# Node stage of a two-layer graph kernel: row statistics used a step later, U and V in separate steps, small statistics operations spread between large ones

## The chip, the cores and the metric

The kernel runs on one core of a Trainium2 chip. The metric is device time in microseconds (us) of one execution. The kernel before ran three times; its median is 1549.8 us.

## What is computed

Inputs are 50000 nodes of 128 features and 12500 edges with their source, destination, two attributes and one of four types. Two graph layers follow one another, each with a residual and a layer normalisation:

```
x = _layernorm(x + gnn0(x, edge_index, edge_type))       # four-relation attention, mixed by a softmax over relations
x = _layernorm(x + gnn1(x, edge_attr, edge_index))       # message MLP, mean per destination, update MLP, LayerNorm with gamma, beta

msgs = relu(concat(x[src], x[dst], edge_attr) @ mW1 + mb1) @ mW2 + mb2
agg  = segment_sum(msgs, dst) / max(count, 1)
upd  = relu(concat(x, agg) @ uW1 + ub1) @ uW2 + ub2 + x
y    = (upd - mean) / sqrt(var + 1e-5) * gamma + beta
```

A node that no edge reaches needs neither attention nor messages: the whole of both layers is for it a chain of dense operations along its row. The kernel does that chain for all nodes in a first stage, the node stage, and later replaces the rows of the nodes that edges reach.

## The kernel before, in words

After a set-up of about 43 us come the node stage (to 652 us of the profile's span), a stage of scans for the softmax over edges, an edge stage for the first layer and one for the second. Only the node stage has its order changed; the last stage calls two of the helpers with new arguments that name the same buffers as before.

**Groups, steps, turns.** The 50000 rows are 98 groups of 512 rows (128 partitions by 4 rows). Every engine runs the same software pipeline by hand: a function `step(turn, k)` handles, for step number n = 4*turn + k, one part of the work of several groups at once. The part with offset d works on group n - d. The first 12 steps and the last 12 are unrolled; the 84 between them are a hardware loop of 21 turns of four steps. `behind` (line 26) turns an offset into a group number and a buffer slot; in the loop these are register values.

**Parts of a group, with the offset before.** Load of the rows by SP. Offset 0: PE transposes the rows (line 669), ACT copies them out of PSUM (729). Offset 1: PE computes x plus x times W_self, with the weights' columns centred so that rows have mean zero, into `pS` (653, 655); ACT squares and sums it for the first norm (717). Offset 2, called b: DVE scales `pS` by the reciprocal deviation and adds beta into `x1` (773); four instructions, one for each row. Offset 3: PE transposes `x1` (646), ACT copies it (711), PE multiplies by the first update matrix, called U (662), ACT applies the relu (724), PE multiplies by the second, called V (689, 691). Offset 4, called a: DVE adds `x1` into `v` (425) and takes its statistics (388), POOL multiplies by gamma into `w` (450). Offset 5, called c: DVE scales `w` and adds `x1`, in place (440), and takes the statistics of the result (388). Offset 6, called f: DVE computes the shift of the last norm (431), ACT writes scale times row plus shift into `o_out` (455), SP stores it.

**Statistics are batched.** A step's batch n holds the sums of the three norms that were taken in step n. Five small operations treat them: `batch_halves` (two DVE operations, lines 397 and 398), `batch_spread` (403), `batch_variance` (408), `batch_root` on ACT (414) and `batch_inverse` on DVE (420). The two buffers `mid` and `sd` are single, `mv` and `rs` have two slots by the parity of the step.

**Order on each engine in a step, before.** DVE: 425, 388 on v, 420 (of batch n-1), in k = 3 the edge logits' first operation (768), 773, 440, 431, in k = 3 the logits' second (783), 388 on w, 397, 398, 403, 408 (of batch n), in k = 3 the logits' third (797). Operations that read what the one before wrote wait on its semaphore. ACT: root (414), 711, 717, 724, 729, in k = 1 and 3 a copy of gathered edge rows (739), 455. PE: 646, 653 and 655, 662, 669, in k = 1 and 3 transposes of gathered edge rows (637), in k = 2 the logits' eight pairs of matmuls (682, 683), 689 and 691. POOL: 450 and two indirect gathers of edge rows (607), an index copy in every other step (601).

**SP's queue in a turn, before** (`turn_of`, line 572), each line waiting for what it moves: load x of the next turn, first half; keep the transposed source rows and destination rows of the edges (570); store `x1`, first half (566); store `o_out` of the previous turn, first half; load x, second half (554); store `x1`, second half; store `o_out`, second half.

**The two normalised writes.** `x1` and `o_out` have four group slots. ACT's copy into `e_t` waits until the rows that lie there have been kept. `w` has four slots, `v` two, `x1_t`, `hid_t` and `x_t` two; the PSUM banks `pT`, `pX`, `pU`, `pV` are single, `pS` has two.

## Time and profile before

| | |
|---|---|
| three runs | 1550.4, 1547.95, 1549.8 us |
| the profiled execution | 1547.57 us |
| span of its profile | 1544.7 us, so 2.9 us lie around it |
| busy over the span | DVE 81%, PE 70%, POOL 57%, ACT 53% |
| node stage | about 47 to 652 us; first full step starts at about 79.5 us |
| granted TensorE clock | full speed in the node stage until its last 15 us or so |

In the timeline, an x4 row merges four instructions: its start is that of the first and its length runs to the end of the last. A row that starts before the one above has ended overlaps it. Idle time stands in brackets with what ended it; "issue" means that nothing the profile shows was waited for. The profile leaves numbers out of names: `x` is also `x1`, `x_t` also `x1_t`, `bank` any PSUM bank.

### The profile page before, as it was taken

How to read it: one execution, taken by the hardware profiler on the slowest of the kernel's cores; microseconds unless marked ns; L12 is line 12 of the kernel's file. 1: busy time of each engine (PE TensorE's matmuls, PEld its weight loads, DVE VectorE, ACT ScalarE, POOL GpSimd, SP SyncE). 2: the span in 40 equal slices, each digit the busy share in tenths (PEclk: the TensorE clock that was granted, in tenths of full speed). 3: DMA queues.
4: the chain of work that ended last, by engine and by line, in shares of the span. 5: the costliest groups of instructions: out<-in, count | busy, mean ns of one | idle time of the engine just before them, and what ended most of it. 6: DMA issues, size and time to landing. Idle time of an engine off the chain costs nothing. (4 is left out here: it accounts for less than half of the span.)

```text
span 1544.7 us, 25958 instructions
## 1 busy us (share of the span) xinstructions
PE 1083.5 (70%) x6284; PEld 798.5 (52%) x6284; DVE 1247.6 (81%) x3956; ACT 825.7 (53%) x2229; POOL 886.9 (57%) x930
## 2 busy tenths in 40 slices
PE   0588887888888888311587778777776029999780
PEld 0476676666666766211464555545555016555550
DVE  3399999999999999899689988989988516777671
ACT  0488888788888888511056455555555013433331
POOL 1555555555555564100027777777777755777775
PEclk9999999999999999755599898998887559999995
DMA  2555455545554554310112222222221144444411
GB/s 62 155 186 181 165 186 173 183 170 173 193 177 156 189 177 160 108 28 2 48 48 80 74 67 68 69 87 74 67 68 43 34 116 132 129 126 127 126 45 35
DMA packets 94589, 173.47 MB, mean 112 GB/s; under 512 B 16086, under 2 KB 44539, under 8 KB 94534
## 3 DMA queue, kind: packets, MB, share of 16 engines
q1 hardware_dynamic: 77666, 141.12, 28.0%
q0 software_dynamic: 16256, 31.43, 7.4%
q8 instruction: 19, 0.31, 0.1%
q10 hardware_dynamic: 616, 0.35, 0.1%
q14 instruction: 32, 0.26, 0.1%
HBM read 90.16 MB, written 84.38 MB: 113 GB/s over the span
## 5 line engine op out<-in xcount | busy, mean ns | idle before, releaser
L450 POOL TENSOR_TENSOR n_w<-n_v,gamma_b 128x512 f32<-128x512 f32 x98 | 124.5, 1270 | 214.3 <-DVE n_v L425 214.3
L607 POOL DMA_INDIRECT e_rows<-in_x_dram,e_idx x200 | 197.8, 989 | 46.6 <-issue 36.1
L1241 POOL TENSOR_TENSOR ent<-ent 128x512 f32<-128x512 f32 x100 | 124.4, 1261 | 158.4 <-DVE ent L1138 156.4
L455 ACT ACTIVATE o_out<-n_w,n_nm,n_rs 128x128 f32<-128x128 f32 x392 | 161.4, 482 | 82.2 <-DVE n_nm L431 82.2
L1062 PE MATMUL bank<-w_rel,s_t 128*128 128x512 f32 x200 | 127.8, 749 | 84.2 <-DVE val L1129 74.7
L662 PE MATMUL bank<-x_t,w_u1x 128*128 128x512 f32 x196 | 109.5, 640 | 85.6 <-ACT x_t L711 85.6
L1257 POOL DMA_INDIRECT x_rows<-x_p,put_ix x100 | 114.3, 1143 | 27.8 <-issue 26.9
L1370 POOL DMA_INDIRECT xs_r<-x_rows,get_ix x100 | 102.3, 1023 | 28.3 <-issue 26.3
L1375 POOL DMA_INDIRECT out_dram<-o_e,out_ix x100 | 101.6, 1016 | 29.5 <-issue 27.7
L773 DVE SCALAR_TENSOR_TENSOR x<-bank,n_rs,beta_b 128x128 f32<-128x128 f32 x392 | 110.2, 344 | 10.2 <-DVE n_rs L420 9.1
L1220 DVE TENSOR_TENSOR_SCAN rel_t<-same_g,tails,bank 128x512 f32<-128x512 f32 x96 | 114.9, 1260 | 0.9 <-PE bank L1069 0.9
L1114 ACT COPY ent<-bank 128x408 f32<-128x408 f32 x100 | 49.8, 498 | 120.6 <-PE bank L1090 104.3
L440 DVE SCALAR_TENSOR_TENSOR n_w<-n_w,n_rs,x 128x128 f32<-128x128 f32 x392 | 111.2, 346 | 0.3
L717 ACT ACTIVATE squares<-bank 128x128 f32<-128x128 f32 x392 | 103.1, 281 | 8.9 <-PE bank L655 8.9
L655 PEld LDWEIGHTS bank<-w_self_id,x_t 128*128 128x128 f32 x784 | 103.8, 193 | 3.7
L691 PEld LDWEIGHTS bank<-w_u,hid_t 128*128 128x128 f32 x784 | 104.3, 194 | 2.5
L655 PE MATMUL bank<-w_self_id,x_t 128*128 128x128 f32 x784 | 104.2, 276 | 0.0
L691 PE MATMUL bank<-w_u,hid_t 128*128 128x128 f32 x784 | 104.0, 276 | 0.0
L1062 PEld LDWEIGHTS bank<-w_rel,s_t 128*128 128x128 f32 x200 | 38.9, 229 | 120.7 <-DVE val L1129 95.2
L1090 PE MATMUL bank<-w_cross,act_t 128*128 128x136 f32 x600 | 94.5, 294 | 9.0 <-ACT act_t L1121 4.5
L1069 PEld LDWEIGHTS bank<-ident,val 128*128 128x128 f32 x400 | 58.3, 169 | 63.6 <-issue 35.6
L1090 PEld LDWEIGHTS bank<-w_cross,act_t 128*128 128x128 f32 x600 | 78.1, 194 | 24.0 <-ACT ent L1114 14.9
(256 smaller groups left out, 3078.5 us busy)
## 6 DMA issues: line engine op xcount, KB each, us to landing
x_in<-in_x_dram SPq DMA_DIRECT2D x49, 512.0 KB
x_rows<-x SPq DMA_DIRECT2D x48, 512.0 KB, 3.0
out_dram<-o_out SPq DMA_DIRECT2D x48, 512.0 KB, 2.8
src_columns<-e_t SPq DMA_DIRECT2D x25, 256.0 KB
dst_columns<-e_t SPq DMA_DIRECT2D x25, 256.0 KB
s_t<-src_columns SPq DMA_DIRECT2D x25, 256.0 KB, 3.4
same_g<-same_run SPq DMA_DIRECT2D x25, 256.0 KB, 3.2
d_t<-dst_columns SPq DMA_DIRECT2D x25, 256.0 KB, 2.8
```

The lines of the kernel that those rows point to most:

```text
L440: ins = dve.scalar_tensor_tensor(w, w, B["rs"][:, slot, NORM2, j:j + 1], residual[:, j, :], ALU.mult, ALU.add)
L450: pool.tensor_tensor(B["w"][:, g.slot], B["v"][:, g.slot % 2], along(gamma_b), ALU.mult).then_inc(t_w, 1)
L455: ins = act.activation(out_rows[:, j, :], B["w"][:, g.slot, j, :], ACT.Identity, bias=B["nm"][:, g.slot % 2, j:j + 1], scale=B["rs"][:, sl ...
L607: pool.indirect_dma_start(e_rows[:, 4 * end + j, :], None, x[:, :], bass.IndirectOffsetOnAxis(ap=e_idx[:, 4 * end + j:4 * end + j + 1], ax ...
L655: ins = pe.matmul(to[:, j * F:(j + 1) * F], x_t[:, g.slot % 2, j * P:(j + 1) * P], w_self_id[:, :], start=False, stop=(j == QUAD - 1))
L691: ins = pe.matmul(pV[:, j * F:(j + 1) * F], hid_t[:, g.slot % 2, j * P:(j + 1) * P], w_u2[:, :], start=False, stop=(j == QUAD - 1))
L773: ins = dve.scalar_tensor_tensor(rows_of(x1, b)[:, j, :], pS[b.slot % 2][:, j * F:(j + 1) * F], B["rs"][:, old, NORM1, j:j + 1], beta_b[:, ...
L1062: pe.matmul(pXW[j % 2][:, :], s_t[:, g.slot, j * P:(j + 1) * P], w_rel[:, :], start=True, stop=True).then_inc(f_XW, 1)
L1090: ins = pe.matmul(pE[0][:, r * EB:(r + 1) * EB], act_t[:, r, j * P:(j + 1) * P], w_cross[:, :], start=(r == 0), stop=(r == 2), skip_group_ ...
L1220: dve.tensor_tensor_scan(rel_t[:, r, :], same_g[:, g.slot, :], pM[r][:, :], start, ALU.mult, ALU.add).then_inc(f_scan, 1)
L1241: pool.tensor_tensor(dest, en[:, :, a, 0:F], en[:, :, b, 0:F], ALU.add).then_inc(done, 1)
L1257: pool.indirect_dma_start(x1_dram[:, :], bass.IndirectOffsetOnAxis(ap=put_ix[:, v.slot, j:j + 1], axis=0), x1_p[:, v.slot, j, :], None, bo ...
```

## The change

ADD, the offset of a, goes from 4 to 5; SCALE, of c, from 5 to 7; the shift f gets an offset of its own, 8; OUT, of ACT's last write, goes from 6 to 9. b goes from offset 2 to 3 (in the diff `at(turn, k, 3)` on DVE). U goes from offset 3 to 4 and V from 3 to 5, while the transposes of `x1` and ACT's copy of them stay at 3. b and c use the reciprocals of batch n-2 in place of n-1, and the shift those of n-1.

A new buffer `y_out` takes c's result, so that c no longer works in place and `w` is free once c has read it; ACT's last write reads `y_out`.

PE's order in a step becomes: V (689, 691), U (662), the transposes of x (669), edge rows, logits, the transposes of `x1` (646), the S matmuls (653, 655). ACT's becomes: the last write (455), root (414), the relu (724), the copy of x (729), edge copy (739), the copy of `x1` (711), the squares (717). The bodies of these blocks are otherwise the same, so the diff below leaves them out. POOL's order is the same. The last turn of SP's queue is one later, as the stores of `o_out` run two turns behind.

```diff
-        ADD, SCALE, OUT = 4, 5, 6
+        ADD, SCALE, SHIFT, OUT = 5, 7, 8, 9
...
-        def tail_scale(dve, g, n, slot, B, residual):
+        def tail_scale(dve, g, n, slot, B, residual, rows_out):
 
             dve.wait_ge(b_rs, n + 1)
             dve.wait_ge(t_w, g.n + 1)
             for j in range(QUAD):
-                w = B["w"][:, g.slot, j, :]
-                ins = dve.scalar_tensor_tensor(w, w, B["rs"][:, slot, NORM2, j:j + 1], residual[:, j, :],
+                ins = dve.scalar_tensor_tensor(rows_out[:, j, :], B["w"][:, g.slot, j, :], B["rs"][:, slot, NORM2, j:j + 1], residual[:, j, :],
                                                ALU.mult, ALU.add)
             ins.then_inc(t_y, 1)
...
-            need(pool, t_out, g.n - 3)
+            need(pool, t_y, g.n - 3)
...
+                        store(turn - 2, 0, o_out, out, t_out, s_out)
+                        load(turn + 1, 1)
+                        store(turn - 2, 1, o_out, out, t_out, s_out)
                         store(turn, 0, x1, x1_dram, c_x1, s_x1)
-                        store(turn - 1, 0, o_out, out, t_out, s_out)
-                        load(turn + 1, 1)
                         store(turn, 1, x1, x1_dram, c_x1, s_x1)
-                        store(turn - 1, 1, o_out, out, t_out, s_out)
...
-                    for turn in range(EG - 2, EG + 1):
+                    for turn in range(EG - 2, EG + 2):

...
-                        b, a, c, f = at(turn, k, 2), at(turn, k, ADD), at(turn, k, SCALE), at(turn, k, OUT)
+                        b, a, c, f = at(turn, k, 3), at(turn, k, ADD), at(turn, k, SCALE), at(turn, k, SHIFT)
                         n, slot, real = batch(turn, k)
-                        before, old, had = batch(turn, k, 1)
+                        last, last_slot, had = batch(turn, k, 1)
+                        used, used_slot, _ = batch(turn, k, 2)
 
 
                         logits = has_edges(turn) and k == 3
+                        if c.real:
+                            need(dve, t_out, c.n - 3)
+                            tail_scale(dve, c, used, used_slot, B, rows_of(x1, c), y_out[:, c.slot])
+                        if had:
+                            batch_spread(dve, last, last_slot, B)
+                        if b.real:
+                            dve.wait_ge(b_rs, used + 1)
+                            if c.real:
+                                dve.wait_ge(t_y, c.n + 1)
+                            need(dve, s_x1[b.slot // 2], 16 * b.turn)
+                            need(dve, c_X, b.n - 3)
+                            for j in range(QUAD):
+                                ins = dve.scalar_tensor_tensor(
+                                    rows_of(x1, b)[:, j, :], pS[b.slot % 2][:, j * F:(j + 1) * F],
+                                    B["rs"][:, used_slot, NORM1, j:j + 1], beta_b[:, :], ALU.mult, ALU.add)
+                            ins.then_inc(c_x1, 1)
+                        if had:
+                            batch_variance(dve, last, last_slot, B)
                         if a.real:
                             tail_add(dve, a, B, pV, c_V, a.n + 1, rows_of(x1, a))
+                        if c.real:
+                            if not b.real:
+                                dve.wait_ge(t_y, c.n + 1)
+                            stats(dve, y_out[:, c.slot], B["st"][:, slot, NORM3]).then_inc(b_st[NORM3], 1)
+                        if a.real:
                             dve.wait_ge(t_v, a.n + 1)
                             stats(dve, B["v"][:, a.slot % 2], B["st"][:, slot, NORM2]).then_inc(b_st[NORM2], 1)
-                        if had:
-
-                            need(dve, t_out, before - 6)
-                            batch_inverse(dve, before, old, B, slice(NORM1, NORM3 + 1))
-                            dve.wait_ge(b_rs, before + 1)
                         if logits:
                             dve.wait_ge(e_L, turn + 1)
                             dve.tensor_scalar(l_low[:, :], pL[:, 0:QUAD * RH], SLOPE, None, ALU.mult).then_inc(e_low, 1)
-                        if b.real:
-                            need(dve, s_x1[b.slot // 2], 16 * b.turn)
-                            need(dve, c_X, b.n - 3)
-                            for j in range(QUAD):
-                                ins = dve.scalar_tensor_tensor(
-                                    rows_of(x1, b)[:, j, :], pS[b.slot % 2][:, j * F:(j + 1) * F],
-                                    B["rs"][:, old, NORM1, j:j + 1], beta_b[:, :], ALU.mult, ALU.add)
-                            ins.then_inc(c_x1, 1)
-                        if c.real:
-                            tail_scale(dve, c, before, old, B, rows_of(x1, c))
-                        if f.real:
-                            tail_shift(dve, f, before, old, B)
+                        if had:
+
+                            need(dve, t_out, last - 7)
+                            batch_inverse(dve, last, last_slot, B, slice(NORM1, NORM3 + 1))
+                        if real:
+                            if c.real:
+                                dve.wait_ge(b_st[NORM3], c.n + 1)
+                            if a.real:
+                                dve.wait_ge(b_st[NORM2], a.n + 1)
+                            batch_halves(dve, n, slot, B)
                         if logits:
                             dve.wait_ge(e_low, turn + 1)
                             dve.tensor_tensor(l_leaky[:, :], pL[:, 0:QUAD * RH], l_low[:, :], ALU.max).then_inc(e_lk, 1)
-                        if c.real:
-                            dve.wait_ge(t_y, c.n + 1)
-                            stats(dve, B["w"][:, c.slot], B["st"][:, slot, NORM3]).then_inc(b_st[NORM3], 1)
-                        if real:
-                            if a.real:
-                                dve.wait_ge(b_st[NORM2], a.n + 1)
-                            if c.real:
-                                dve.wait_ge(b_st[NORM3], c.n + 1)
-                            batch_halves(dve, n, slot, B)
-                            batch_spread(dve, n, slot, B)
-                            batch_variance(dve, n, slot, B)
+                        if f.real:
+                            tail_shift(dve, f, last, last_slot, B)
                         if logits:
                             dve.wait_ge(e_lk, turn + 1)
                             dve.tensor_tensor(
```

## Rows read from the trace of the kernel before

**Rows 1.** Window of all full steps; columns: length, busy us and count by engine, clock, DMA share, GB/s
```profile
79.53:610.64 531.11, 443.76 (x3074) 363.85 (x3072) 493.25 (x2140) 437.42 (x1486) 301.26 (x314) 1.00 0.53 177
```
**Rows 2.** The same view, the four steps of one turn of the loop
```profile
303.30:309.00 5.70, 4.39 (x28) 3.37 (x28) 5.30 (x23) 3.96 (x15) 3.23 (x3) 1.00 0.63 207
309.00:314.57 5.57, 4.55 (x32) 3.81 (x32) 5.33 (x25) 5.06 (x18) 3.46 (x4) 1.00 0.29 106
314.57:320.31 5.74, 4.90 (x38) 4.16 (x37) 5.30 (x25) 4.60 (x17) 3.23 (x3) 1.00 0.83 271
320.31:326.96 6.65, 5.83 (x42) 4.78 (x40) 6.00 (x28) 5.80 (x20) 3.49 (x4) 1.00 0.37 131
sum 23.66, PE 19.67 PEld 16.12 DVE 21.92 ACT 19.43 POOL 13.41; mean PE 4.92 PEld 4.03 DVE 5.48 ACT 4.86 POOL 3.35
```
**Rows 3.** Waits from 200 to 500 us: who for whom, total us, times, longest
```profile
PE bank L662 <- ACT x_t L711: 46.7, 38, 1.7
...
DVE x L773 <- DVE n_rs L420: 5.4, 25, 0.2
...
DVE n_v L425 <- issue: 4.2, 13, 0.3
```
**Rows 4.** Timeline of DVE, one step of the loop (k = 0)
```profile
303.30 0.69 DVE L425 TENSOR_TENSOR n_v<-bank,x 128x512 f32<-128x512 f32 x1 [0.33 <-issue]
304.02 0.87 DVE L388 BATCH_NORM_STATS2 n_st<-n_v 128x6 f32<-128x128 f32 x4
304.81 0.21 DVE L420 RECIPROCAL n_rs<-n_sd 128x12 f32<-128x12 f32 x1
305.22 1.13 DVE L773 SCALAR_TENSOR_TENSOR x<-bank,n_rs,beta_b 128x128 f32<-128x128 f32 x4 [0.20 <-DVE n_rs L420]
306.26 1.13 DVE L440 SCALAR_TENSOR_TENSOR n_w<-n_w,n_rs,x 128x128 f32<-128x128 f32 x4
307.31 0.16 DVE L431 SCALAR_TENSOR_TENSOR n_nm<-n_mv,n_rs 128x4 f32<-128x4 f32 x1
307.43 0.87 DVE L388 BATCH_NORM_STATS2 n_st<-n_w 128x6 f32<-128x128 f32 x4
308.41 0.18 DVE L397 TENSOR_TENSOR n_mv<-n_st 128x16 f32<-128x16 f32 x1
308.50 0.17 DVE L398 TENSOR_TENSOR n_mid<-n_st 128x8 f32<-128x8 f32 x1
308.70 0.17 DVE L403 SCALAR_TENSOR_TENSOR n_mid<-n_mid 128x8 f32<-128x8 f32 x1
308.90 0.17 DVE L408 TENSOR_TENSOR n_mv<-n_mv,n_mid 128x8 f32<-128x8 f32 x1
```
**Rows 5.** Timeline of DVE, starts of two unrolled steps behind the loop
```profile
610.64 0.69 DVE L425 TENSOR_TENSOR n_v<-bank,x 128x512 f32<-128x512 f32 x1
...
616.16 0.69 DVE L425 TENSOR_TENSOR n_v<-bank,x 128x512 f32<-128x512 f32 x1
```
**Rows 6.** Timeline of SP's queue: a load and the keep behind it
```profile
315.91 0.35 SPq L554 DMA_DIRECT2D x_in<-in_x_dram  x1
316.46 0.33 SPq L570 DMA_DIRECT2D src_columns<-e_t  x1
```
**Rows 7.** The view of rows 1, over the burst that holds these transfers
```profile
314.90:321.00 6.10, 5.42 (x41) 4.83 (x42) 5.65 (x24) 4.96 (x18) 3.23 (x3) 1.00 0.83 280
```
**Rows 8.** DMA issues from 200 to 500 us: count, KB each, median us to landing
```profile
x_rows<-x SPq DMA_DIRECT2D x25, 512.0 KB, 3.0
...
e_rows<-in_x_dram,e_idx POOLq DMA_INDIRECT x101, 3.3
```
**Rows 9.** Timeline of DVE, first use of line 440
```profile
76.81 1.13 DVE L440 SCALAR_TENSOR_TENSOR n_w<-n_w,n_rs,x 128x128 f32<-128x128 f32 x4
```
**Rows 10.** Timeline near the stage's end: last full-width add, last output write
```profile
638.06 0.69 DVE L425 TENSOR_TENSOR n_v<-bank,x 128x512 f32<-128x512 f32 x1
...
647.75 1.65 ACT L455 ACTIVATE o_out<-n_w,n_nm,n_rs 128x128 f32<-128x128 f32 x4 [1.02 <-DVE n_nm L431]
```

More of the change, by code:

```diff
@@ L700, in step @@
                     def step(turn, k):
+                        g, (n, slot, _) = at(turn, k, OUT), batch(turn, k, 2)
+                        if g.real:
+                            need(act, s_out[g.slot // 2], 16 * g.turn)
+                            tail_out(act, g, slot, B, y_out[:, g.slot], rows_of(o_out, g))
                         n, slot, real = batch(turn, k, 1)
@@ L706, in step @@
                             batch_root(act, n, slot, B, slice(NORM1, NORM3 + 1))
[L707 to L720 removed]
+                        g = at(turn, k, 4)
                         if g.real:
@@ L739, in step @@
                             act.copy(e_t[:, end, :], pE[:, :]).then_inc(e_ts[end], 1)
-                        g, (n, slot, _) = at(turn, k, OUT), batch(turn, k, 1)
+                        g = at(turn, k, 3)
                         if g.real:
-                            need(act, s_out[g.slot // 2], 16 * g.turn)
-                            tail_out(act, g, slot, B, rows_of(o_out, g))
+                            act.wait_ge(c_X, g.n + 1)
+                            need(act, c_U, g.n - 1)
+                            act.copy(x1_t[:, g.slot % 2, :], pX[:, :]).then_inc(c_x1t, 1)
+                        g, (n, slot, _) = at(turn, k, 1), batch(turn, k)
+                        if g.real:
+                            act.wait_ge(c_S, g.n + 1)
+                            need(act, b_sq, g.n)
+                            for j in range(QUAD):
+                                ins = act.activation(squares[:, j, :], pS[g.slot % 2][:, j * F:(j + 1) * F], ACT.Square,
+                                                     accum_out=B["mv"][:, slot, NORM1, j, 1:2])
+                            ins.then_inc(b_sq, 1)
                     steps(act, step)
@@ L1446, in step @@
                             need(act, h_put[g.slot], 64 * g.turn)
-                            tail_out(act, late(g), slot, B2, o_e[:, g.slot])
+                            tail_out(act, late(g), slot, B2, B2["w"][:, g.slot], o_e[:, g.slot])
                         g = at(turn, k, TURN)
@@ L1501, in step @@
                             dve.wait_ge(h_R, c.n + 1)
-                            tail_scale(dve, late(c), before, old, B2, split(qR[c.slot % 2][:, :]))
+                            tail_scale(dve, late(c), before, old, B2, split(qR[c.slot % 2][:, :]), B2["w"][:, c.slot])
                         if m.real:
```

75 lines of the change are left out of this document (31 added, 44 removed).

## The prediction

> **What bounds the kernel now.** I read four views in this order. The busy times over the full steps of the node stage come first [rows 1]: of 531.11 us DVE is busy 493.25 (93%), PE 443.76, ACT 437.42, POOL 301.26, and the DMA engines have a share of 0.53. The 90 steps between those two starts take 5.90 us each. DVE is then the suspect, but its other 7% must be explained. The waits do that [rows 3]: PE waits for ACT's copy of `x1`, while DVE waits for no other engine in any long wait. It waits for its own reciprocal (5.4 us in 25 of some 51 steps) and at the loop's branch (4.2 us in 13). One turn shows the pattern [rows 2]: 5.70, 5.57, 5.74 and 6.65 us, the last with the edge logits and the branch, together 23.66, of which DVE is busy 21.92. One step in the timeline shows the rest [rows 4]: DVE's starts follow one another without a hole for another engine. So the node stage lasts as long as DVE's instructions and the waits between them, and only these count.
>
> Look at the starts, not the lengths. Operations that don't depend on one another overlap: 398 starts 0.09 after 397, which is 0.18 long; 420 starts 0.79 after the first of four 388 that last 0.87. Where one reads what the one before wrote, the overlap is gone and a semaphore is added: 403 starts 0.20 after 398, 397 starts 0.98 after 388.
>
> **DVE's step, before and after.** From start to start the step of rows 4 is 425 0.72, 388 0.79, 420 0.41, 773 1.04, 440 1.05, 431 0.12, 388 0.98, 397 0.09, 398 0.20, 403 0.20, 408 0.10: 5.70, up to 309.00 [rows 2, 4]. The change keeps every one of these instructions and orders them so:
> - 440 1.05. Then 403, whose input is a step old. 773 behind it must wait for the end of 440, since b now writes the slot of `x1` that c has just read: that end is 0.08 after 403's start, plus 0.04 for a semaphore (440 ends at 307.39, 388 starts at 307.43). 0.12.
> - 773 1.04, 408 0.10 (input a step old).
> - 425 0.61: the 0.72 less the 0.11 of its wait, as 388 on `y_out` doesn't depend on it. Then 388 0.79 and 388 0.79.
> - 420, behind which 397 waits for the last 388: 0.08 plus the 0.11 between 388's end and 397's start, 0.19.
> - 397 0.09, 398 0.10, 431 0.10, taken like 397: what they read is older than the instruction before.
>
> The sum is 4.98. The reciprocal's gap needs care. In 25 of 51 steps it is 0.2 us [rows 3], in the others I see none, so it isn't the reciprocal but what the sequencer does for a loop's register value before 773; behind the loop two starts are only 5.52 apart [rows 5]. I keep it in half the steps, now behind the wait for 440. So compare 5.70 with 5.15, and 5.52 with 4.98: about 0.55 a step. Logits and branch are taken as unchanged (the logits' operations also sit between others now; at most 0.1 a turn).
>
> **Both ends of that size.** Upwards: if the 0.17 of gap hides as well, 0.63 a step in half the steps, 0.59 on average. Downwards: the new order has a few more waits on loop values on DVE (for `t_out` before c, for `t_y` before b), and one such gap costs 0.2 [rows 3]; in every fourth step that is 0.05. I take 0.50 a step, nearer to the step's own sum than to the losses. There are 94 steps that hold a, b and c (numbers 7 to 100): 94 x 0.50 = 47 us.
>
> **What is costed at nothing, and its cover.** PE: the same matmuls, 19.67 us a turn beside DVE's 21.7 (23.66 - 2.0) [rows 2]. U and V now read what ACT wrote a step earlier, so the waits of rows 3 go; V is first in PE's step and a wants it 2.3 us into DVE's. ACT: 19.43 a turn. It now waits in mid-step for 408 (2.4 us into the step), and root is done at about 2.8, while 420 wants it at 4.5: 1.7 us of cover. POOL: 3.35 a step. Gamma follows a, which ends 3.0 into the step instead of 0.7, so both gathers go 2.3 us later; POOL is done by about 6.9, the last gather lands 3.3 after its issue [rows 8], by about 10, and PE wants the rows two steps on, after 10.2. Close, but PE has 2.0 us a turn to spare.
>
> **SP's queue.** The store of `x1`'s second half is now last in the turn, and b is an offset later, so load x (first half) and both keeps, which are behind it, are issued in step k = 2 instead of k = 1. The load is wanted two steps on. The keep of the source rows is tighter: ACT's copy into `e_t` in k = 3 waits for it. The store goes at 2.4 into the step; store, load and keep are 1.31 MB, at the 280 GB/s of such a burst [rows 6, 7] 4.7 us, plus 1.1 (512 KB take 1.9 at that rate and land after 3.0 [rows 8]): 8.2. ACT can't be there before 5.0 + 2.4 = 7.4. At worst 0.8 late, inside ACT's 1.7 of cover. `x1` and `o_out` are stored three steps before their slots are wanted, as against landings of 3 us.
>
> **Ends of the stage.** c starts two steps later. Before, DVE's first c is at 76.81 [rows 9]. In those two extra steps a and b still run, and DVE waits there for PE anyway, so I take +1.5 us, between 0 and two c's with their statistics, 4. At the other end 11.3 us pass from the last 425 to the end of the last write (638.06 to 649.40) [rows 10]. After: rest of that step 2.9, two steps with c alone at 3.2, the last batch and shift 1.3, the write 1.8, 12.4, so +1.
>
> **Sum.** 47 - 1.5 - 1 = 44.5 us. Against the profiled execution's own 1547.57 (span 1544.7 and 2.9 around it) that is 1503; the median of the runs is 2.2 above it: 1549.8 - 44.5 = 1505.
>
> **A rule that speaks against it.** Rows 4 show overlap of independent operations. The Trainium skill, "VectorE: DVE Perf Modes", section "The DRAIN you can't avoid", says that the next operation doesn't start until the pipeline has emptied and that a semaphore costs nothing extra. By that rule a new order would buy nothing of the 0.08 to 0.11 at each start; the trace disagrees for 397 and 398, and the same section allows earlier starts where nothing holds the next one.
>
> **The rivals.**
> 1. **No more overlap than before.** The holes go, but the new neighbours don't overlap. For it: I see the overlap only for a few pairs. Against: 398 behind 397, 440 behind 773, 420 behind 388 all show it [rows 4]. A turn then can't be below DVE's busy 21.92, plus the branch's 0.33 and twice 0.20 that stay: 22.65, a gain of 1.0 a turn or 0.25 a step: 94 x 0.25 = 24, less 2.5: 1528. 8%. This is also what the skill's rule gives.
> 2. **ACT takes over in its full steps.** Steps with an edge copy hold 5.06 to 5.80 us of ACT's work [rows 2], though part of that belongs to the step before. If two steps a turn last 0.3 longer than DVE's: 23.5 turns x 0.6 = 14 us back, 1519. Against: 19.43 a turn is below 21.7. 12%.
> 3. **Slower: SP's order.** The keep lands late, ACT stands before `e_t` and root behind it comes late for 420, once a turn. The cover left is 1.7 - 0.8 = 0.9. The gain is 4 x 0.50 = 2.0 a turn, so it decides from 2.9 us later than I work out (11.1 instead of 8.2). At 3.5 us: 0.6 x 23.5 = 14 above 1549.8 and 2.5 for the ends: 1566. For it: two loads and stores and both keeps now come together. Against: it would need half the burst's rate. 5%.
> 4. **The change doesn't do it:** the spread operations cost the same start to start wherever they are, and the sequencer's gaps grow: 1550. 3%.
>
> **The numbers.** The forecast holds with 70% (within 1492 to 1515), rival 1 with 8, rival 2 with 12, rival 3 with 5, rival 4 with 3; the last 2% are still larger gains. The range for 8 in 10 goes from 1492 (0.59 a step and better ends) up to 1522, past rival 2. Faster by over 0.2% (3 us, about what a measurement of this kernel can tell): 0.92; within: 0.03; slower: 0.05.
>
> **What would show it.** In the loop a turn of DVE near 21.7 us; 397 under 0.25 behind 420; 773 0.12 (or 0.3 in half the steps) behind 403; 388 about 0.61 behind 425; PE's waits for L711 gone; PE and ACT with short waits for DVE; the last write's end at about 605 us. Wrong it would be if DVE waits for PE's V, for ACT's root or for `t_w`, if 739 or 637 waits for a DMA, or if pairs that don't depend on one another start a full length apart.

## The result, and the profile after

The kernel after took 1505.6 us (median of four runs, 1504.56 to 1511.78), the kernel before beside it 1549.4 (1547.95 to 1550.4): a ratio of 0.9726, 95% interval 0.9699 to 0.9754, or 43.8 us less. The forecast was 1505. The profiled execution took 1505.36 us with a span of 1503.6. Engines are busy nearly the same over the span (DVE 81%, PE 72, POOL 59, ACT 54); what changed is how long DVE takes for its step.

Line numbers of after: 439 is c (before 440), 770 is b (773), 454 ACT's last write (455), 449 gamma (450), 735 the copy of `x1` (711), 741 the squares (717), 654 U, 645 and 647 V, 682 the transposes of `x1`, 689 and 691 S, 787, 800 and 805 the logits' operations on DVE. In the experiments lines behind 439 can move by a few.

First the windows of one turn, from one start of c to the next; the columns are those of [rows 1], and [rows 2] hold the turn of before.

```profile
301.88:307.21 5.33, 3.15 (x27) 2.83 (x25) 5.07 (x23) 3.90 (x15) 2.78 (x4) 1.00 0.59 222
307.21:312.27 5.06, 4.47 (x33) 3.63 (x32) 4.96 (x24) 4.26 (x14) 3.10 (x4) 1.00 0.11 26
312.27:317.38 5.11, 5.11 (x41) 4.51 (x41) 5.07 (x24) 4.51 (x18) 3.72 (x5) 1.00 0.46 147
317.38:323.70 6.32, 6.32 (x44) 4.96 (x44) 5.56 (x27) 6.05 (x26) 3.96 (x5) 1.00 0.94 331
sum 21.82, PE 19.05 PEld 15.94 DVE 20.66 ACT 18.73 POOL 13.55; mean PE 4.76 PEld 3.99 DVE 5.17 ACT 4.68 POOL 3.39
```

A turn went from 23.66 to 21.82 us. DVE's busy time in it fell too, from 21.92 to 20.66, with the same instructions: busy time counts the stretch in which two overlap only once. So more of them now overlap, and the idle time shrank from 1.74 to 1.16. The turn has less PE, ACT and POOL work than time. PE is busy throughout the windows of k = 2 and k = 3 (5.11 of 5.11 and 6.32 of 6.32 us), so only the waits can tell whether it holds DVE up.

The waits from 200 to 500 us (engine, line, for whom: total us, times, longest) answer to [rows 3]:

```profile
POOL n_w L449 <- DVE n_v L425: 88.9, 55, 2.4
PEld bank L682 <- DVE x L770: 36.9, 29, 2.4
PE bank L682 <- DVE x L770: 29.9, 21, 2.2
...
ACT n_sd L414 <- DVE n_mv L408: 26.0, 32, 1.4
...
DVE x L770 <- issue: 6.2, 28, 0.2
DVE y_out L439 <- issue: 6.1, 14, 0.4
```

PE, ACT and POOL wait for DVE, and DVE for none of them, PE included. In the unrolled kernel below, whose turn is shorter still (20.46 us on average), DVE doesn't wait for PE either. No run gave PE more work, so how much it has to spare is not shown. PE's 46.7 us of waiting for ACT's copy are gone. What DVE has left are its waits at the loop's branch (439, once a turn, 0.4) and before b (770, in 28 of some 55 steps, 0.2).

The timeline of DVE, the start of step k = 0 and all of k = 1, stands against [rows 4]:

```profile
301.88 1.15 DVE L439 SCALAR_TENSOR_TENSOR y_out<-n_w,n_rs,x 128x128 f32<-128x128 f32 x4 [0.43 <-issue]
302.96 0.15 DVE L403 SCALAR_TENSOR_TENSOR n_mid<-n_mid 128x8 f32<-128x8 f32 x1
303.34 1.12 DVE L770 SCALAR_TENSOR_TENSOR x<-bank,n_rs,beta_b 128x128 f32<-128x128 f32 x4 [0.23 <-issue]
...
307.21 1.14 DVE L439 SCALAR_TENSOR_TENSOR y_out<-n_w,n_rs,x 128x128 f32<-128x128 f32 x4
308.27 0.16 DVE L403 SCALAR_TENSOR_TENSOR n_mid<-n_mid 128x8 f32<-128x8 f32 x1
308.53 1.13 DVE L770 SCALAR_TENSOR_TENSOR x<-bank,n_rs,beta_b 128x128 f32<-128x128 f32 x4
309.57 0.16 DVE L408 TENSOR_TENSOR n_mv<-n_mv,n_mid 128x8 f32<-128x8 f32 x1
309.65 0.68 DVE L425 TENSOR_TENSOR n_v<-bank,x 128x512 f32<-128x512 f32 x1
310.25 0.86 DVE L388 BATCH_NORM_STATS2 n_st<-y_out 128x6 f32<-128x128 f32 x4
311.03 0.85 DVE L388 BATCH_NORM_STATS2 n_st<-n_v 128x6 f32<-128x128 f32 x4
311.80 0.20 DVE L420 RECIPROCAL n_rs<-n_sd 128x12 f32<-128x12 f32 x1
311.98 0.18 DVE L397 TENSOR_TENSOR n_mv<-n_st 128x16 f32<-128x16 f32 x1
312.08 0.17 DVE L398 TENSOR_TENSOR n_mid<-n_st 128x8 f32<-128x8 f32 x1
312.16 0.15 DVE L431 SCALAR_TENSOR_TENSOR n_nm<-n_mv,n_rs 128x4 f32<-128x4 f32 x1
312.27 1.14 DVE L439 SCALAR_TENSOR_TENSOR y_out<-n_w,n_rs,x 128x128 f32<-128x128 f32 x4
```

Read the starts. 403 and 408 are the two small operations that the change moved away from 398. 403 is 0.17 long and 0.20 behind 398 before; now it starts before c's last instruction has ended (308.27, that one ends at 308.35). 408 costs 0.08 between its start and 425's. 420 fills the wait of 397 for the last 388: from 388 to 397 it is 0.95 with 420 in between, where it was 0.98 with nothing. b can't overlap c, and pays for it: 0.26 behind 403 here, 0.38 in k = 0.

In the unrolled steps ahead of the loop the same order runs without these gaps. Two starts of c there, from the same view:

```profile
84.89 1.16 DVE L439 SCALAR_TENSOR_TENSOR y_out<-n_w,n_rs,x 128x128 f32<-128x128 f32 x4
85.97 0.15 DVE L403 SCALAR_TENSOR_TENSOR n_mid<-n_mid 128x8 f32<-128x8 f32 x1
86.14 1.13 DVE L770 SCALAR_TENSOR_TENSOR x<-bank,n_rs,beta_b 128x128 f32<-128x128 f32 x4
...
89.84 1.13 DVE L439 SCALAR_TENSOR_TENSOR y_out<-n_w,n_rs,x 128x128 f32<-128x128 f32 x4
```

4.95 us, where two starts were 5.52 apart [rows 5]. The last add and the last write of the stage answer to [rows 10]:

```profile
594.54 0.69 DVE L425 TENSOR_TENSOR n_v<-bank,x 128x512 f32<-128x512 f32 x1
...
604.98 1.65 ACT L454 ACTIVATE o_out<-y_out,n_nm,n_rs 128x128 f32<-128x128 f32 x4 [0.69 <-DVE n_nm L431]
```

**Where the 43 us are.** The last write starts 42.8 us sooner (647.75 to 604.98), the profiled executions differ by 42.2, and what follows the last write is no shorter (898.6 us to the end of the span, 897.0 before): all of it is the node stage. The loop gives 21 turns x 1.84 = 38.6; ten unrolled full steps 10 x 0.57 = 5.7; the first c is 1.4 later (78.18 against [rows 9]) and the tail from the last add to the end of the last write is 0.8 longer (12.1 against 11.3): 42.1. The sizes of a turn and a step in that sum are those of single ones. As a check on them, from the first c to the last full-width add it is 561.2 us before (76.81 to 638.06) and 516.4 after (78.18 to 594.54): 44.9 less, and with the ends 42.7.

### The profile page after: what moved, and what is told of

The parts are those of the page before. It is cut to its first block and busy times, and to the rows that moved or that the text cites. A ratio compares the mean times of both kernels' runs of the same rounds, so it can differ in the third digit from the quotient of the medians.

```text
span 1503.6 us, 26147 instructions
## 1 busy us (share of the span) xinstructions
PE 1079.0 (72%) x6284; PEld 806.0 (54%) x6284; DVE 1216.0 (81%) x3966; ACT 810.5 (54%) x2231; POOL 886.9 (59%) x930
## 3 DMA queue, kind: packets, MB, share of 16 engines
q1 hardware_dynamic: 77666, 141.12, 28.3%
## 5 line engine op out<-in xcount | busy, mean ns | idle before, releaser
L607 POOL DMA_INDIRECT e_rows<-in_x_dram,e_idx x200 | 197.2, 986 | 46.7 <-issue 35.5
L454 ACT ACTIVATE o_out<-y_out,n_nm,n_rs 128x128 f32<-128x128 f32 x392 | 163.2, 517 | 8.5 <-DVE n_nm L431 8.5
L439 DVE SCALAR_TENSOR_TENSOR y_out<-n_w,n_rs,x 128x128 f32<-128x128 f32 x392 | 112.1, 347 | 10.3 <-issue 8.7
L691 PEld LDWEIGHTS bank<-w_self_id,x_t 128*128 128x128 f32 x784 | 109.0, 201 | 4.2
L647 PEld LDWEIGHTS bank<-w_u,hid_t 128*128 128x128 f32 x784 | 108.3, 200 | 4.6
L691 PE MATMUL bank<-w_self_id,x_t 128*128 128x128 f32 x784 | 109.5, 285 | 0.0
L647 PE MATMUL bank<-w_u,hid_t 128*128 128x128 f32 x784 | 107.9, 283 | 0.0
L1070 PEld LDWEIGHTS bank<-w_rel,s_t 128*128 128x128 f32 x200 | 38.6, 228 | 121.5 <-DVE val L1137 95.8
L654 PE MATMUL bank<-x_t,w_u1x 128*128 128x512 f32 x196 | 101.0, 597 | 1.4 <-ACT x_t L735 1.4
L682 PE MATMUL bank<-ident,x 128*128 128x128 f32 x392 | 63.2, 284 | 52.2 <-DVE x L770 52.1
```

The lines of the kernel that those rows point to most:

```text
L439: ins = dve.scalar_tensor_tensor(rows_out[:, j, :], B["w"][:, g.slot, j, :], B["rs"][:, slot, NORM2, j:j + 1], residual[:, j, :], ALU.mult ...
L454: ins = act.activation(out_rows[:, j, :], rows_in[:, j, :], ACT.Identity, bias=B["nm"][:, g.slot % 2, j:j + 1], scale=B["rs"][:, slot, NOR ...
L607: pool.indirect_dma_start(e_rows[:, 4 * end + j, :], None, x[:, :], bass.IndirectOffsetOnAxis(ap=e_idx[:, 4 * end + j:4 * end + j + 1], ax ...
L647: ins = pe.matmul(pV[:, j * F:(j + 1) * F], hid_t[:, g.slot % 2, j * P:(j + 1) * P], w_u2[:, :], start=False, stop=(j == QUAD - 1))
L691: ins = pe.matmul(to[:, j * F:(j + 1) * F], x_t[:, g.slot % 2, j * P:(j + 1) * P], w_self_id[:, :], start=False, stop=(j == QUAD - 1))
L1070: pe.matmul(pXW[j % 2][:, :], s_t[:, g.slot, j * P:(j + 1) * P], w_rel[:, :], start=True, stop=True).then_inc(f_XW, 1)
```

## The experiments

Times are medians of four runs; the ratio to the kernel before, run beside them, has its 95% interval. An average over the loop's 84 steps is taken from the starts in DVE's timeline, from the first step of the loop to the first behind it. Between kernels, the parts outside the node stage differ by up to 8 us though their code is the same (from the last write's start to the end of the span it is 895 to 903 us), so a few us between two kernels are not the node stage; there I read DVE's turn, or the node stage alone.

### The two small operations put back

```diff
-                        if had:
-                            batch_spread(dve, last, last_slot, B)
...
-                        if had:
-                            batch_variance(dve, last, last_slot, B)
...
                             batch_halves(dve, n, slot, B)
+                            batch_spread(dve, n, slot, B)
+                            batch_variance(dve, n, slot, B)
```

> Only the place of two small operations is undone: 403 and 408 stand again right behind 398, on the batch of their own step; every offset stays. Theory (the spread of the small operations pays by removing two waits of DVE on itself): 398 to 403 and 403 to 408 are 0.20 us each again instead of one 0.10 and one 0.12 between large ones. Per step the pair costs 0.40 at its new place and gives back 0.10 at the old one (770 must wait for 439 with or without 403 between them: 1.17 to it instead of 1.05 plus 0.12, and 0.10 of 408), so +0.30 us less what is not seen, 98 steps: 20 to 29 us above the changed kernel's 1505.6, so 1526 to 1535. Rival (the gain came from the later statistics and from U and V, the spread is decoration): 1506 within 3 us.

Measured: 1542.3 us, ratio 0.9954 (0.9937 to 0.9971), 36.7 above the kernel after. The timeline of DVE:

```profile
303.81 0.17 DVE L398 TENSOR_TENSOR n_mid<-n_st 128x8 f32<-128x8 f32 x1
304.01 0.17 DVE L403 SCALAR_TENSOR_TENSOR n_mid<-n_mid 128x8 f32<-128x8 f32 x1
304.21 0.17 DVE L408 TENSOR_TENSOR n_mv<-n_mv,n_mid 128x8 f32<-128x8 f32 x1
304.30 0.16 DVE L431 SCALAR_TENSOR_TENSOR n_nm<-n_mv,n_rs 128x4 f32<-128x4 f32 x1
304.44 1.16 DVE L439 SCALAR_TENSOR_TENSOR y_out<-n_w,n_rs,x 128x128 f32<-128x128 f32 x4
305.69 1.12 DVE L768 SCALAR_TENSOR_TENSOR x<-bank,n_rs,beta_b 128x128 f32<-128x128 f32 x4
```

The chain 398, 403, 408 costs 0.20 twice again, as in [rows 4]. As expected, nothing comes back between c and b: on average over the loop's 84 steps b starts 1.36 us behind c here, without 403 between them, and 1.36 behind it in the kernel after, with 403. b waits for the end of c whatever stands between, so 403 there is free. The cost is still above the 20 to 29 us of the expectation: the average step of the loop is 0.36 us longer than after (a turn of 23.26 against 21.82), where at most 0.30 had been taken. More than four fifths of the change's gain (36.7 of 43.8) hang on these two operations. The other 7 us belong to the rest of the change together (the later use, U and V, the orders of PE, ACT and SP); no run separates them.

### The loop unrolled, after and before

```diff
-                with eng.Fori(3, EG - 1) as turn:
+                for turn in range(3, EG - 1):
...
-                    with sp.Fori(2, EG - 2) as turn:
+                    for turn in range(2, EG - 2):
```

The kernel after:

> The changed kernel with the node stage's loop written out on all engines and on SP's queue, so that every value that a wait compares with is a constant. Theory (21.82 us a turn in the loop against 4.93 to 4.95 a step ahead of it: about 1.5 us a turn is what the loop's register values and its branch cost DVE): a turn of 20.3 us, 21 turns x 1.5 = 31 us less, about 1474. Rival 1 (PE, 19.05 us busy a turn, becomes the bound and DVE begins to wait for it): a turn of 20.8 to 21.3, 1485 to 1495. Rival 2 (the straight code has to be fetched, which costs as much as the loop): 1500 to 1510.

The kernel before, with the same edit:

> The kernel before, with the same loop written out. Theory: its turns of 23.66 us become 22.63, as in the unrolled steps behind the loop (5.52, 5.53, 5.52, 6.06): 21 x 1.03 = 22 us less, about 1528. Then the change is worth 54 us between unrolled kernels and 44 between looped ones: the new order exposes 0.5 us a turn more of the loop's overhead. Rival (fetching straight code costs as much as the loop): 1545 to 1552.

Measured: after unrolled 1477.4 us (ratio 0.9539, 0.9524 to 0.9555), before unrolled 1529.8 (0.9868, 0.9852 to 0.9885). The loop's registers and branch cost 19.9 us before and 28.3 after: the change exposes 8.4 us more of them, 0.10 in each of the 84 steps. Without the loop the change is worth 52.4 us. Both theories held (1474 and 1528). The starts agree: an average turn goes from 23.65 to 22.71 us before and from 21.82 to 20.46 after, which is 19.6 and 28.5 us in 21 turns. One step of the unrolled kernels, from DVE's timeline, after and then before:

```profile
303.53 0.69 DVE L425 TENSOR_TENSOR n_v<-bank,x 128x512 f32<-128x512 f32 x1
...
308.50 0.68 DVE L425 TENSOR_TENSOR n_v<-bank,x 128x512 f32<-128x512 f32 x1
```

```profile
301.74 0.69 DVE L425 TENSOR_TENSOR n_v<-bank,x 128x512 f32<-128x512 f32 x1
...
307.30 0.69 DVE L425 TENSOR_TENSOR n_v<-bank,x 128x512 f32<-128x512 f32 x1
```

4.97 against 5.56; the next one before is 5.52, as in [rows 5].

### Several turns in the loop's body

```diff
-                with eng.Fori(3, EG - 1) as turn:
-                    for k in range(4):
-                        step(turn, k)
+                with eng.Fori(0, (EG - 4) // 3) as third:
+                    for m in range(3):
+                        for k in range(4):
+                            step(third * 3 + (3 + m), k)
```

> The changed kernel with three turns in the loop's body, on all engines and in SP's queue (7 passes in place of 21). The unrolled form saved 28 us of 21 turns, 1.34 a turn. Theory A (the branch is a third of it, 0.43 before 439 and 0.08 ahead of it; the rest, about 0.8 a turn, is the register arithmetic of the waits and stays): 14 branches fewer x 0.5 = 7 us, about 1499. Theory B (all of it is the branch and what has to be loaded behind it): two thirds of 28, 19 us, about 1487. Rival: the longer body costs more arithmetic: 1506 or more.

Measured: 1518.5 us (0.9794, 0.9776 to 0.9812), slower than the loop of one turn: neither theory held. The rival's number did (1506 or more), but not its reason, since nothing points at more arithmetic. Some of the later steps of the body run at the unrolled speed (335.82 to 340.79 from c to c, 4.97), but at each of the six branches back DVE stands still, for 3.4 to 5.1 us. From its waits, 200 to 500 us, and its timeline:

```profile
DVE y_out L439 <- issue: 16.1, 4, 4.7
```

```profile
308.78 1.14 DVE L439 SCALAR_TENSOR_TENSOR y_out<-n_w,n_rs,x 128x128 f32<-128x128 f32 x4 [3.66 <-issue]
```

The queue of instructions moved more as well. The rows of the DMA queues, of after and then of this kernel (packets, MB, share):

```profile
q14 instruction: 33, 0.27, 0.1%
```

```profile
q14 instruction: 72, 0.59, 0.1%
```

So I took the stop for a fetch of code that is no longer at hand when the branch goes back, and tried a body of two turns (ten passes, and one more turn unrolled):

```diff
-                with eng.Fori(3, EG - 1) as turn:
-                    for k in range(4):
-                        step(turn, k)
-                for turn in (EG - 1, EG, EG + 1):
+                with eng.Fori(0, (EG - 5) // 2) as pair:
+                    for m in range(2):
+                        for k in range(4):
+                            step(pair * 2 + (3 + m), k)
+                for turn in (EG - 2, EG - 1, EG, EG + 1):
```

> The changed kernel with two turns in the loop's body (10 passes, and one turn more written out). With three turns every branch cost DVE 3.7 to 5 us, but the later turns of a body ran at unrolled speed (4.97 a step). Theory A (that long stall comes when a body is too long for what the sequencer holds, and two turns already are): 10 x 4.5 us of stalls less 10 to 13 of arithmetic, about 1537, and more packets on the instruction queues, 72 with three turns against 33. Theory B (two turns still fit): no long stall, about 1493, packets as in the changed kernel.

Measured: 1499.9 us (0.9679, 0.9639 to 0.9718), 5.7 below after. The branch costs 0.44, as with one turn, there is no long stop, and that queue has 36 packets:

```profile
319.09 1.15 DVE L439 SCALAR_TENSOR_TENSOR y_out<-n_w,n_rs,x 128x128 f32<-128x128 f32 x4 [0.44 <-issue]
```

```profile
q14 instruction: 36, 0.29, 0.1%
```

Two turns take 42.78 us from branch to branch (319.09 to 361.87), 21.39 each. So theory B held for the stall, but not for the time: 1493 was expected. The node stage from its first load to its last write is 10.4 us shorter than after (551.6 against 562.0), and what follows it 4.1 longer. For this kernel the limit lies between eight and twelve steps in the body. That it is a limit of instructions at hand fits the packets and the fully unrolled kernel, which never jumps back: it moved 70 packets there and has no stops (from 100 to 560 us no wait of DVE is over 0.2). No run measured the fetch itself, and the rows don't say which engine that queue serves.

### Is it DVE, or ACT close behind?

One copy more on ACT in each step (128x512 from PSUM into a spare tile), and in another kernel one copy of 128x128 more on DVE:

```diff
+                            need(act, z_spare, g.n)
+                            act.copy(spare[:, :], pT[:, :]).then_inc(z_spare, 1)
                             act.copy(x_t[:, g.slot % 2, :], pT[:, :]).then_inc(c_xt, 1)
...
                             batch_variance(dve, last, last_slot, B)
+                            need(dve, z_spare, last)
+                            dve.tensor_copy(spare[:, :], beta_b[:, :]).then_inc(z_spare, 1)
```

> The changed kernel plus one more copy of 128x512 on ACT in every step (into a spare tile that nothing reads), 0.47 us of start to start, 1.9 a turn. Theory (DVE is the bound and ACT's spare time is real: its waits for 408 and for the squares are about 2.5 us a turn): at most 10 us more, 1506 to 1516. Rival (ACT is as much a bound as DVE, its waits being in the wrong steps): all of it shows, 24 turns x 1.9 = 45 us, 1551.

> The changed kernel plus one more copy of 128x128 on DVE in every step behind 408 (into a spare tile that nothing reads): a copy of that size starts 0.13 us ahead of the next one in the set-up's rows. Theory (DVE is still the bound): 98 x 0.13 to 0.2 = 13 to 20 us more, 1518 to 1526. Rival (PE or ACT is now the bound): 1506 within 4 us.

Measured: with more on ACT 1507.9 us (0.973, 0.9714 to 0.9747), with more on DVE 1522.7 (0.9837, 0.981 to 0.9864). The windows of one turn, first with more on ACT, then with more on DVE:

```profile
303.43:325.26 21.83, 19.34 (x138) 16.11 (x136) 20.66 (x95) 20.43 (x72) 13.57 (x15) 1.00 0.54 192
```

```profile
309.48:331.92 22.44, 19.25 (x140) 16.14 (x139) 21.18 (x99) 18.71 (x68) 13.54 (x15) 1.00 0.53 187
```

1.70 us more of ACT a turn leave the turn at 21.83; 0.52 more of DVE's busy time make it 22.44, 0.62 longer. Both theories held. DVE is the bound, and ACT has at least 1.7 us a turn to spare.

### SP's order, and U in the step of `x1`

The stores of `x1` put back in their old places among the others:

```diff
+                        store(turn, 0, x1, x1_dram, c_x1, s_x1)
                         store(turn - 2, 0, o_out, out, t_out, s_out)
                         load(turn + 1, 1)
-                        store(turn - 2, 1, o_out, out, t_out, s_out)
-                        store(turn, 0, x1, x1_dram, c_x1, s_x1)
                         store(turn, 1, x1, x1_dram, c_x1, s_x1)
+                        store(turn - 2, 1, o_out, out, t_out, s_out)
```

> Only the order of SP's queue in a turn is that of before: x1's stores ahead of o_out's, load and second halves as they were, o_out still two turns behind. Theory (DVE alone sets the length of a step, transfers are covered): no change, 1505.6 within 3 us, and no wait of ACT before the copy into e_t in either kernel. Rival (the burst behind the store of x1's second half costs the changed kernel some wait once a turn): faster by up to 5 us here if the order was at fault, or slower by as much if the new order is what avoids a wait.

Measured: 1510.7 us (0.9748, 0.9732 to 0.9765), 5.1 above after. ACT's last write now waits for the store of `o_out`:

```profile
ACT o_out L454 <- DMA out_dram<-o_out: 25.9, 28, 1.6
```

That is ahead of root, but DVE's turn stays 21.81 (303.88 to 325.69): the wait is covered. The node stage, from its first load to its last write, is 3.2 longer (565.2 against 562.0) and what follows it 2.3, so about 3 us lie in the stage outside the turn that I looked at. Of these 1.0 is in the loop (an average turn of 21.86 against 21.82) and 1.7 behind it. So 1505.6 within 3 was missed by 2, and the rival's up to 5 us is at most 3 in this stage. That is all the order may be worth.

Then U and the relu moved back into the step of the transposes of `x1`, U last in PE's step and the relu last in ACT's:

```diff
-                        g = at(turn, k, 4)
-                        if g.real:
-                            pe.wait_ge(c_x1t, g.n + 1)
...
+                        g = at(turn, k, 3)
+                        if g.real:
+                            pe.wait_ge(c_x1t, g.n + 1)
...
-                        g = at(turn, k, 4)
-                        if g.real:
-                            act.wait_ge(c_U, g.n + 1)
...
+                        g = at(turn, k, 3)
+                        if g.real:
+                            act.wait_ge(c_U, g.n + 1)
```

> The changed kernel with U back in the step of x1's transposes: PE's order V, T, edges, X, S, U and ACT's relu behind the squares; V and all DVE parts stay. Theory (a step of its own for U lets PE go on without waiting in mid-step for ACT's copy of x1): PE waits again for that copy, up to 0.3 to 0.8 us a step, and has only about 2.8 us a turn to spare, less in the steps with logits and edge rows; DVE begins to wait for V or for the sums in pS now and then: 5 to 25 us more, 1510 to 1530. Rival (DVE alone counts and U's step is free either way): 1506 within 3 us.

Measured: 1509.9 us (0.9742, 0.9722 to 0.9761), 4.3 above after, but DVE's turn is 21.82 (302.26 to 324.08), the same; the node stage is 2.0 longer (564.0 against 562.0), the rest 1.4. The time falls between the two expectations, and by DVE's turn the rival is the one that held. PE waits for ACT's copy of `x1` again, and DVE has no wait for PE or ACT:

```profile
PEld bank L693 <- ACT x_t L730: 16.1, 28, 0.8
```

A step of its own for U buys nothing that this kernel can use in the loop.

### Statistics used a step sooner

The kernel with 403 and 408 put back, and b, c and f at offsets 2, 6 and 7 with the reciprocals of the last batch; 420 stands first in DVE's step.

```diff
-        ADD, SCALE, SHIFT, OUT = 5, 7, 8, 9
+        ADD, SCALE, SHIFT, OUT = 5, 6, 7, 8
...
-                        used, used_slot, _ = batch(turn, k, 2)
+                        used, used_slot = last, last_slot
```

> The kernel e1_clustered (1542.3: small operations together, statistics a step later, U and V in steps of their own) with the last undone too: b, c, the shift and the last write use the statistics a step sooner (offsets 2, 6, 7, 8), so the reciprocal 420 must be DVE's first operation in a step; PE's and ACT's orders, V's step and a's place stay those of the changed kernel. Theory (the later use is what takes ACT's root out of DVE's way, and is needed for this order): 408, root and 420 now stand in one chain at the step's edge, at least 0.6 us of idle DVE a step and more where ACT is still busy with its last write: 98 x 0.6 = 59 us or more, 1600 or above. Rival (only the spread of the small operations mattered, as its 37 of 44 us say): 1542 within 10 us.

Measured: 1745.1 us (1.1273, 1.1237 to 1.1308), the theory's way (1600 or above) and far beyond 1600. Waits from 200 to 500 us:

```profile
ACT o_out L454 <- DVE n_nm L431: 112.7, 38, 3.6
...
DVE n_rs L420 <- ACT n_sd L414: 71.5, 38, 2.0
```

A ring takes the whole step, about 7.9 us: DVE's shift (431) at its end, ACT's last write (1.65) that waits for it, root behind that on ACT, 420 behind root, and the rest of DVE's step behind 420. In the kernel after this ring is cut, since 420 works on a batch that nothing needs before the next step. With ACT's last write first, the later use is what the order stands on. The kernel before, with root ahead of ACT's last write, used the statistics as soon without such a ring.

The other way round, the kernel before with V at offset 4 and first on PE, a at 5, c at 6 and ahead of b, the last write at 7:

```diff
-        ADD, SCALE, OUT = 4, 5, 6
+        ADD, SCALE, OUT = 5, 6, 7
...
+                        g = at(turn, k, 4)
+                        if g.real:
+                            pe.wait_ge(c_hid, g.n + 1)
+                            need(pe, t_v, g.n)
...
+                        if c.real:
+                            tail_scale(dve, c, before, old, B, rows_of(x1, c))
                         if b.real:
+                            if c.real:
+                                dve.wait_ge(t_y, c.n + 1)
...
-                        if c.real:
-                            tail_scale(dve, c, before, old, B, rows_of(x1, c))
```

> The kernel before with only V moved to a step of its own (V at offset 4 and first in PE's step, a at 5, c at 6, the last write at 7); statistics are used as before and stand together as before. Because a later c shares its slot of x1 with b, c now comes ahead of b and b waits for it. Theory (DVE never waited for PE, so more room for PE gives nothing, and b's wait for c costs 0.1 to 0.2 us a step): 1555 to 1570 against 1549.5. Rival (V's own step is where a part of the 44 us came from): 1540 or less.

Measured: 1655.4 us (1.0687, 1.0641 to 1.0732); both expectations were far off. Waits from 200 to 500 us:

```profile
ACT x_t L711 <- PE bank L655: 65.9, 25, 3.6
PE bank L645 <- DVE n_v L425: 59.2, 33, 3.3
```

The bank of V is single, so V waits until a of the same step has read it, and everything behind V on PE is late, then ACT behind PE, and at last DVE, whose 420 waits 38.7 us in all for ACT's root. In the kernel after V and a have the same offset, so that V waits only for the a of the step before. Too much moved in this run to price V's place by itself.

### One operation more between others

The unrolled kernel after, with the shift (431) moved from behind 398 to between 403 and b, a step later:

```diff
-                        b, a, c, f = at(turn, k, 3), at(turn, k, ADD), at(turn, k, SCALE), at(turn, k, SHIFT)
+                        b, a, c, f = at(turn, k, 3), at(turn, k, ADD), at(turn, k, SCALE), at(turn, k, OUT)
...
                             batch_spread(dve, last, last_slot, B)
+                        if f.real:
+                            tail_shift(dve, f, used, used_slot, B)
...
-                        if f.real:
-                            tail_shift(dve, f, last, last_slot, B)
```

> The unrolled form of the changed kernel (1477.4) with the shift operation 431 taken from the end of the step and put between 403 and 770 of the next, where DVE waits about 0.09 us for the end of 439 anyway. Theory: 0.08 to 0.1 less a step on DVE, 98 steps: 8 to 10 us, 1468. Rival (ACT's last write then starts 1.2 us later in the step, so that root, U and the copies come later and PE or ACT, at 19 us busy of 20.5 a turn, takes over): 1477 to 1490.

Measured: 1474.6 us (0.9512, 0.9473 to 0.955), 2.8 below the unrolled kernel and the fastest of all; its interval overlaps that one's, so no gain is shown by the times, and the 1468 of the theory was missed. In the timeline the shift stands in the wait of b for c:

```profile
302.47 1.13 DVE L439 SCALAR_TENSOR_TENSOR y_out<-n_w,n_rs,x 128x128 f32<-128x128 f32 x4
303.51 0.22 DVE L403 SCALAR_TENSOR_TENSOR n_mid<-n_mid 128x8 f32<-128x8 f32 x1
303.66 0.15 DVE L431 SCALAR_TENSOR_TENSOR n_nm<-n_mv,n_rs 128x4 f32<-128x4 f32 x1
303.73 1.11 DVE L772 SCALAR_TENSOR_TENSOR x<-bank,n_rs,beta_b 128x128 f32<-128x128 f32 x4
```

c to b is 1.26 with two small operations in it, as with one or none. A step from a to a is 4.89 (299.95 to 304.84), 0.08 less. On average over the 84 steps it is 0.06 less (a turn of 20.20 against 20.46), 5.3 us; but from the end of these steps to the last write it is 2.5 longer, and the node stage as a whole 3.2 shorter. The theory had counted the size of one good step 98 times and nothing for the end.

## Why the prediction was right

**The bound.** DVE's own instructions and the waits between them: shown. More on DVE made the turn longer by what it added, more on ACT left it alone, and neither U's old place nor SP's old order changed it.

**The sum of starts.** 4.98 us was forecast for a step without the loop's gaps; 4.95 and 4.93 came (c at 84.89, 89.84 and 94.77), 4.97 in the unrolled kernel. Term by term: 425 to 388 0.61 forecast, 0.60 measured; 388 to 388 0.79 and 0.78; 420 to 397 0.19 and 0.18; 408 0.10 and 0.08; b 1.04 and 1.04.

**The term that was wrong: 0.12 for b behind 403.** It was the overhang of c (0.08) plus a semaphore of 0.04. Without the loop it is 0.17 (85.97 to 86.14), so from c's end at 86.05 it is 0.09; in the loop it was 0.18 to 0.38 in the turn shown and 0.30 on average over the 84 steps, where 0.12, and 0.3 in half the steps, had been forecast. The 0.04 came from a 388 behind 440, whose wait is the same in kind, but its price was not. Most of the other terms came up to 0.02 shorter than forecast, which gave a part of that back. With the gaps of register values the loop's steps were 5.33, 5.06, 5.11 and 6.32, where 4.98 to 5.15 and a branch had been forecast: 0.46 gained on average in the loop (1.84 / 4) and not 0.50, and 0.57 outside it.

**The loop's gap.** I kept the 0.17 in half the steps, which is what the waits show (28 of 55). But the pair of unrolled kernels gives 8.4 us more of loop cost after the change, and b's gap is hardly part of it: against the unrolled steps it adds 0.50 us to an average turn, where the gap behind the reciprocal added 0.45 before. What grew is the way from 431 to what follows it (0.33 a turn; in the turn shown 0.20 and 0.19 to c, where unrolled steps have 0.07 to 0.11), and the branch (0.43 against 0.33). Small operations that had followed one another with their own 0.2 us waits gave the sequencer time; overlapped, they no longer do. That is my reading of these gaps, not tested by itself.

**The ends.** Forecast: fill 1.5, drain 1. Measured: 1.4 and 0.8.

**How much of the closeness is luck.** The sum came out at 42.1 us and not at 44.5: the loop's 84 steps gave 3.4 less than 0.50 each, the ten others 0.7 more, the ends cost 0.3 less. The profiled executions differ by 42.2. The medians differ by 43.8 only because the profiled execution of before lies 1.8 below its median and that of after 0.3 below. So the mechanism held and the sum was some 5% too large; that the forecast still lies within 1 us of the median is chance. One of the bounds was summed wrongly too: if 0.17 hides in half the steps, these gain 0.72 and the average is 0.63, not 0.63 and 0.59; with 94 x 0.63 = 59 less 2.5 for the ends the bound would be 1493, next to the 1492 that was stated.

**The rivals.** *No more overlap* (1528): out. DVE's busy time a turn fell by 1.26 and the turn is below 22.65. This is where the row and the rule were at odds. The rule of the Trainium skill, "VectorE: DVE Perf Modes", section "The DRAIN you can't avoid", is that the next operation starts only when the pipeline has emptied and that a semaphore costs nothing extra. Taken without that section's own exception for operations that are not held, it doesn't hold for this kernel: 403 starts 0.08 before c ends, and the two operations put back among their own inputs cost 36.7 us. That run doesn't tell lost overlap and semaphore apart. The same page of the Trainium skill, in its section "Two Vector instructions with no wait between them", makes only an operation that is held wait for the end of every earlier one, and with that the trace agrees. *ACT takes over* (1519): out, as ACT bore 1.7 us more a turn. *SP's order, slower* (1566): out; there is no wait of ACT or PE for a DMA in the loop, and the order before was not better. *The change doesn't do it* (1550): out.

**The cover.** PE, ACT and POOL were costed at nothing, and in the loop they cost nothing: from 100 to 560 us DVE has no wait for any of them. PE's waits for ACT went as forecast, but the cover would have been there with them: with U back in its old step DVE's turn doesn't move.

## What to carry to other kernels

Where one engine bounds a stage, write down the start of each of its instructions and look for those that wait for the one just before them: a small operation that reads its neighbour's result cost its whole length and a little more here (0.20 for 0.17), and 0.08 or nothing in the shadow of a larger one. If such a place exists only for an older result, use the result a step later, and then check that no ring of engines closes within the step. When the order is tight, price the loop next: here the body's registers and branch cost 28 us of 1505, and a body of two turns gave back 6 (10 in the node stage) while one of three lost 13.

## What I had not expected of the hardware

- **A loop body can be too long.** With twelve steps in the body DVE stopped for 3.4 to 5.1 us at each branch back, and a queue of instructions moved 72 packets; with four or eight steps the branch cost 0.4 and there were 33 or 36 packets.
- **A wait for the operation just ahead on the same engine has no single price.** From the end of the one ahead to the start of the waiting operation it was 0.04 (388 behind 440), 0.11 (397 behind 388) [rows 4] and 0.09 (b behind c), besides the lost overlap of 0.08.
- **In these two kernels the hardware loop costs the bounding engine more where its order is tighter.** 19.9 us over 84 steps before, 28.3 after, 0.24 and 0.34 a step.
